# Self-attention layer: q and k of each head in contiguous blocks of 128 positions, with only the three causal blocks computed

## The edit

In the self layer (`own_kv`) the twelve part DMAs no longer write the stacks. They write a landing tile with the old interleaved order of positions, of which there is one for q and one for k; two VectorE copies per batch (`move`, 48 partitions x 4096 bf16 each, in slots 10 and 11) then bring it into the stacks with each head's 128-position halves contiguous. `moved` frees the landing tile for the next batch's DMAs and lets the maxima start. The layer takes the causal form: twelve `max` units in place of sixteen, eight `exp` units of up to four heads each, and masks of 128 x 128. Within a half the positions are permuted, and the mask table, the layout of v, and the writes of `full`, `vT` and `oT` follow that order. The split maximum is now transposed by TensorE, copied by ScalarE and sent by two DMAs of ScalarE's queue, where there were six of SyncE's.

```diff
-    i = np.arange(SEQ)
-    tok = (i % 16) * 16 + i // 16
-    hide = np.where(tok[None, :] > tok[:, None], HIDDEN_SCORE, 0)
-    put("head_mask_q", hide.reshape(2, 128, SEQ).transpose(1, 0, 2).reshape(128, -1))
-    put("head_mask_k", hide.T.reshape(2, 128, SEQ).transpose(1, 0, 2).reshape(128, -1))
+    place = (p % 8) * 16 + p // 8
+    hide = np.where(place[None, :] > place[:, None], HIDDEN_SCORE, 0)
+    put("head_tri_q", hide)
+    put("head_tri_k", hide.T)
...
-    causal = layer == "cross1"
+    causal = layer != "cross0"
...
         fill[ROWS] += [("v_flat", 2, 0), ("stack", 2, 1)]
+        fill[10].append(("move", 2, 0))
+        fill[11].append(("move", 2, 1))
...
-    USES = {"proj": 1, "rows": 0 if own_kv else 1, "norm": 1, "v_rows": 1, "oT": 1, "y": 0 if own_kv else 1}
+    USES = {"proj": 1, "rows": 1, "norm": 1, "v_rows": 1, "oT": 1, "y": 0 if own_kv else 1}
...
+            landing = [sb(f"{which}_landing", [48, HEADS, SEQ], BF16) for which in "qk"]
...
-        PEAK_DMAS = 16 * (6 if own_kv else 1)
+        PEAK_DMAS = 16 * (2 if own_kv else 1)
         v_in, values_ready = sem("v_in"), sem("values_ready")
+        moved = sem("moved")
...
         def heads_of(stack, p, h, lo, n):
 
             if own_kv:
-                first = HEADS * lo + h
-                return stack[:, p, :, :].rearrange("p a n -> p (a n)")[:, first:first + HEADS * (n - 1) + 1:HEADS]
+                return by_half(stack, p)[:, lo // 128, h, :]
             return stack[:, p, h, lo:lo + n]
+
+        def by_half(stack, p):
+
+            return stack[:, p, :, :].rearrange("p a n -> p (a n)").rearrange("p (q h c) -> p q h c", q=2, h=HEADS)
...
                     if what == "stack":
-                        if n == 0 and (s[0] is not None or s[1] >= TURN):
+                        if own_kv:
+                            if n == 0 and not_first(s):
+                                sp.wait_ge(moved, after(s, 2, 0))
+                                sp.sem_inc(passed_sp, 1)
...
-                            sp.dma_start(q_stack[8 * i:8 * i + 8, b, :, :], part[:, c, 0, :]).then_inc(stack_in[b], 16)
-                            sp.dma_start(k_stack[8 * i:8 * i + 8, b, :, :], part[:, d, 1, :]).then_inc(stack_in[b], 16)
+                            to_q = landing[0][8 * i:8 * i + 8] if own_kv else q_stack[8 * i:8 * i + 8, b, :, :]
+                            to_k = landing[1][8 * i:8 * i + 8] if own_kv else k_stack[8 * i:8 * i + 8, b, :, :]
+                            sp.dma_start(to_q, part[:, c, 0, :]).then_inc(stack_in[b], 16)
+                            sp.dma_start(to_k, part[:, d, 1, :]).then_inc(stack_in[b], 16)
...
-                    elif what == "parts" and own_kv:
-
-                        sp.wait_ge(peak_ready, after(s, 1, 1))
-                        for n in range(3):
-                            row = q_stack[96 + n:97 + n, b, :, :].rearrange("o a n -> o (a n)")
-                            for q in range(2):
-                                sp.dma_start(row[:, 128 * HEADS * q:128 * HEADS * (q + 1)], peak_part[:, b, q, n, :])\
-                                   .then_inc(peak_in[b], 16)
...
-                    if own_kv:
-                        out = out.rearrange("p (b r h) -> p b h r", b=2, h=HEADS)
-                        src = src.rearrange("p (b h r) -> p b h r", b=2, h=HEADS)
...
                         if n == 2:
                             if not_first(s):
                                 act.wait_ge(v_in, after(s, 16, 0))
-                            act.activation(vT[:], misc[:, 0:SEQ], ACT.Identity, bias=w["bias"][:, 2:3]).then_inc(v_ready, 1)
+                            act.activation(vT[:].rearrange("p (r h q) -> p h q r", r=8, h=HEADS),
+                                           misc[:, 0:SEQ].rearrange("p (h q r) -> p h q r", h=HEADS, q=2),
+                                           ACT.Identity, bias=w["bias"][:, 2:3]).then_inc(v_ready, 1)
                             act.wait_ge(v_ready, after(s, 1, 1))
                             act.sem_inc(misc_free, 1)
                         else:
-                            act.activation(full[:, n, :], misc[:, 0:SEQ], ACT.Identity, bias=w["bias"][:, n:n + 1])\
+                            act.activation(full[:, n, :].rearrange("p (q h r) -> p h q r", q=2, h=HEADS),
+                                           misc[:, 0:SEQ].rearrange("p (h q r) -> p h q r", h=HEADS, q=2),
+                                           ACT.Identity, bias=w["bias"][:, n:n + 1])\
                                .then_inc(misc_free, 1)
...
-                    elif what == "rows" and not own_kv:
+                    elif what == "rows":
                         act.wait_ge(misc_full, m(1))
                         act.activation(peak_rows[:, b, :], misc_b[0:48, :], ACT.Copy).then_inc(misc_free, 1)
                         act.wait_ge(misc_free, m(2))
-                        act.dma_start(q_stack[96:99, b, :, :], peak_rows[:, b, :]).then_inc(peak_in[b], 16)
+                        if own_kv:
+                            for half in range(2):
+                                act.dma_start(by_half(q_stack, b)[96:99, half], peak_rows[:, b, 128 * half:128 * half + 128])\
+                                   .then_inc(peak_in[b], 16)
+                        else:
+                            act.dma_start(q_stack[96:99, b, :, :], peak_rows[:, b, :]).then_inc(peak_in[b], 16)
...
-                            act.activation(oT[:, b, :, :], misc[:, 0:SEQ].rearrange("p (j r) -> p j r", r=16), ACT.Copy)\
+                            act.activation(oT[:, b, :, :].rearrange("p j (q r) -> p j q r", q=2),
+                                           misc[:, 0:SEQ].rearrange("p (q j r) -> p j q r", q=2, j=16), ACT.Copy)\
...
+                    elif what == "move":
+
+                        if n == 0:
+                            if s[0] is not None or s[1] >= TURN:
+                                dve.wait_ge(probs_free, after((s[0], s[1] - TURN), NEXP, NEXP + RING))
+                            dve.wait_ge(stack_in[b], after_turn(s, STACK_DMAS, STACK_DMAS))
+                        stack = (q_stack, k_stack)[n]
+                        out = stack[0:48, b, :, :].rearrange("p a n -> p (a n)").rearrange("p (g j r) -> p g j r", g=32, j=16)
+                        dve.tensor_copy(out, landing[n][:].rearrange("p j (g r) -> p g j r", g=32)).then_inc(moved, 1)
...
-                                first = HEADS * 128 * kh + h
-                                ins = nc.tensor.transpose(misc[:, c:c + 8], v_flat[:, first:first + HEADS * 127 + 1:HEADS], ident[0:8, 0:8])
+                                first = 2 * h + kh
+                                ins = nc.tensor.transpose(misc[:, c:c + 8], v_flat[:, first:first + 32 * 127 + 1:32], ident[0:8, 0:8])
...
-                            pe.wait_ge(stack_in[b], after_turn(s, STACK_DMAS, STACK_DMAS))
+                            if own_kv:
+                                pe.wait_ge(moved, after(s, 2, 2))
+                            else:
+                                pe.wait_ge(stack_in[b], after_turn(s, STACK_DMAS, STACK_DMAS))
...
```

More of the change, by code:

```diff
@@ L36 @@
                      ("earlier", EXPERTS * EXPERTS), ("inv_freq", 1), ("rot_sign", 1),
-                     ("tri_q", 128), ("tri_k", 128), ("head_mask_q", 2 * SEQ), ("head_mask_k", 2 * SEQ), ("seg_mask", A_KEYS)):
+                     ("tri_q", 128), ("tri_k", 128), ("head_tri_q", 128), ("head_tri_k", 128), ("seg_mask", A_KEYS)):
     TABLE[_name] = (sum(c for _, c in TABLE.values()), _cols)
@@ L120, in prepare @@
     c1["tri_q"], c1["tri_k"] = tri("tri_q"), tri("tri_k")
-    own["mask_q"] = keep("head_mask_q", [128, 2, 512], BF16)
-    own["mask_k"] = keep("head_mask_k", [128, 512], BF16)
+    own["tri_q"], own["tri_k"] = tri("head_tri_q"), tri("head_tri_k")
     chip["seg_mask_b"] = seg_mask_b = keep("seg_mask_b", [128, 4, A_KEYS], BF16)
@@ L330, in _ @@
                 ins.then_inc(tern_ready, 1)
-                for dst, src in ((c1["tri_q"], "tri_q"), (c1["tri_k"], "tri_k"), (seg_mask_b, "seg_mask")):
+                for dst, src in ((c1["tri_q"], "tri_q"), (c1["tri_k"], "tri_k"), (own["tri_q"], "head_tri_q"),
+                                 (own["tri_k"], "head_tri_k"), (seg_mask_b, "seg_mask")):
                     for i in range(4):
                         dve.tensor_copy(dst[:, i, :], mask_of[src])
[L334 to L337, removed]
                 qkv = raw_qkv[:].rearrange("p (j f) -> p j f", j=16)
@@ L853, in attention_layer @@
         o = sb("o", [128, TURN, 2, D])
+        peak_rows = sb("peak_rows", [48, TURN, SEQ], BF16)
         if own_kv:
+            landing = [sb(f"{which}_landing", [48, HEADS, SEQ], BF16) for which in "qk"]
             vT = sb("vT", [128, SEQ])
@@ L863, in attention_layer @@
             v_all = sb("v_all", [128, TILES, D])
-            peak_rows = sb("peak_rows", [48, TURN, SEQ], BF16)
             oT = sb("oT", [128, TURN, SEQ])
@@ L922, in do @@
```

(6 more changed lines are left out.)

## What the kernel has to compute

```python
qkv = jnp.einsum('bse,ef->bsf', inputs, qkv_kernel) + qkv_bias     # inputs = layernorm(x)
qkv_heads = qkv.reshape(b, heads, s, -1)                           # (8, 16, 256, 24)
q, k, v = jnp.split(qkv_heads, 3, axis=-1)                         # 8 features each
scale = 1.0 / np.sqrt(2.0 * hidden)
qk = jnp.einsum('bhse,bhte->bhst', q, k) * scale
mask = jnp.triu(jnp.full((s, s), -jnp.inf, dtype=jnp.float32), k=1)
attn = jax.nn.softmax(qk + mask, axis=-1)
out = jnp.einsum('bhst,bhte->bhse', attn, v).reshape(b, s, e)      # x = x + out
```

## Baseline

| what | before |
|---|---|
| time, median of 3 runs | 1888.33 us (1884.43 to 1894.84) |
| span of the profiled execution | 1887.1 us |
| granted TensorE clock, mean over the span | 0.790 |
| PE busy | 1463.2 us, 78% |
| PEld busy | 833.0 us, 44% |
| DVE busy | 812.4 us, 43% |
| ACT busy | 682.4 us, 36% |
| POOL busy | 367.2 us, 19% |

### Profiler output for the unedited kernel

One profiled execution on the slowest core, in us unless ns is written; L12 is line 12 of the kernel. 1 busy time (PEld: TensorE's weight loads), 2 busy tenths in 40 slices (PEclk: granted clock), 3 DMA queues, 4 the chain that ended last, 5 costly groups with the idle time before them and its releaser, 6 DMA issues. The chain is left out here.

```text
span 1887.1 us, 27059 instructions
## 1 busy us (share of the span) xinstructions
PE 1463.2 (78%) x9209; PEld 833.0 (44%) x9209; DVE 812.4 (43%) x2075; ACT 682.4 (36%) x1468; POOL 367.2 (19%) x451
## 2 busy tenths in 40 slices
PE   2699999638788747999757999999996367777465
PEld 1376776414344425666523334333332244454233
DVE  7476765324335256666522122222221243433565
ACT  1266666213333346777511221222212122323121
POOL 0477787111101032111210000000000110100100
PEclk9799999768989978999955566676667577877687
DMA  4200000031321130000012220222200223221000
GB/s 121 19 2 0 0 0 2 23 34 18 30 23 20 16 89 1 1 0 1 0 20 20 21 21 11 21 20 21 22 4 6 39 25 29 27 25 18 1 1 22
DMA packets 81036, 36.44 MB, mean 19 GB/s; under 512 B 30217, under 2 KB 77888, under 8 KB 80832
## 3 DMA queue, kind: packets, MB, share of 16 engines
q1 hardware_dynamic: 80144, 35.06, 14.9%
q10 hardware_dynamic: 816, 0.39, 0.2%
HBM read 12.83 MB, written 1.05 MB: 7 GB/s over the span
## 5 line engine op out<-in xcount | busy, mean ns | idle before, releaser
L1034 ACT ACTIVATE cross_probs<-cross_scores_exp 128x1024 f32<-128x1024 f32 (+1 forms) x128 | 117.3, 918 | 287.3 <-PE cross_scores_exp L1231 148.3
L1094 DVE TENSOR_REDUCE cross_peak<-cross_scores_max 128x2 f32<-128x512 f32 (+1 forms) x224 | 146.0, 685 | 142.9 <-PE cross_scores_max L1198 141.3
L1094 DVE TENSOR_REDUCE self_peak<-self_scores_max 128x2 f32<-128x512 f32 x128 | 88.5, 691 | 234.7 <-PE self_scores_max L1198 234.7
L1198 PE MATMUL self_scores_max<-k_stack,q_stack 96*128 96x256 bf16 x256 | 142.0, 644 | 0.0
L1220 PE MATMUL self_scores_exp<-q_stack,k_stack 128*128 128x256 bf16 x256 | 140.6, 639 | 0.0
L1034 ACT ACTIVATE self_probs<-self_scores_exp 128x1024 f32<-128x1024 f32 x64 | 65.6, 1025 | 199.3 <-PE self_scores_exp L1220 199.3
L1584 DVE TENSOR_TENSOR moe_h_low<-moe_h,moe_h_high 128x512 fp32r<-128x512 f32 x128 | 88.1, 689 | 75.7 <-ACT moe_h_high L1572 75.2
L516 POOL TENSOR_TENSOR seg_swapped<-seg_swapped,table 128x256 f32<-128x256 f32 x128 | 100.0, 781 | 66.5 <-DVE seg_swapped L622 66.5
L564 ACT ACTIVATE seg_probs<-seg_scores,seg_neg_peak 128x80 f32<-128x80 f32 x256 | 80.5, 327 | 81.5 <-DVE seg_neg_peak L625 81.5
L968 POOL TENSOR_TENSOR cross_full<-cross_term 128x256 f32<-128x256 f32 x32 | 23.2, 725 | 397.5 <-DVE cross_term L1089 397.5
L1569 ACT ACTIVATE moe_h<-moe_h,b 128x512 f32<-128x512 f32 x128 | 84.7, 662 | 38.2 <-PE moe_h L1616 33.1
(11 more groups left out here) (379 smaller groups left out, 3068.1 us busy)
## 6 DMA issues: line engine op xcount, KB each, us to landing
q_stack<-cross_part SPq DMA_DIRECT2D x96, 64.0 KB
k_stack<-cross_part SPq DMA_DIRECT2D x96, 64.0 KB
moe_raw<-in_L_ffn_W SPq DMA_DIRECT2D x16, 256.0 KB, 3.1
q_stack<-self_part SPq DMA_DIRECT2D x48, 64.0 KB
k_stack<-self_part SPq DMA_DIRECT2D x48, 64.0 KB
self_yT<-self_oT SPq DMA_DIRECT2D x128, 8.0 KB
seg_w_qkv<-in_L_attn_W_qkv SPq DMA_DIRECT2D x1, 1536.0 KB
self_v_flat<-self_vT SPq DMA_DIRECT2D x8, 128.0 KB
```

Source lines behind the costliest of these rows:

```text
L1034: act.activation(probs[:, n % RING, 0:cols], p2[n % 2][:, 0:cols], ACT.Exp, scale=score_scale).then_inc(exp_done, 1)
L1094: dve.reduce_max(peak[:, b, qh, h:h + nh], p1[n % 2][:].rearrange("p (h k) -> p h k", h=nh), AX.X)\
L1198: ins = mm(heads[:, i, k0:k0 + wide], lhs, heads_of(k_stack, b, h0 + i, k0, wide)[0:96], start=False, stop=(i == nh - 1 and k0 + wide == k ...
```

## Expected

With TensorE no longer the bound, a latency chain paces the self layer: 223.5 + 15 + 32 = 270 us instead of 424. With the ends, about 157 us less was summed: 1730 us, range 1688 to 1780.

## On the chip

New time over old: 0.9187, so faster.

| | before | after |
|---|---|---|
| time, median of 4 runs each | 1888.56 us | 1733.97 us |
| ratio after/before, 95% interval | | 0.9187, 0.9161 to 0.9213 |
| span of the profiled execution | 1887.1 us | 1736.1 us |
| granted TensorE clock, whole span | 0.790 | 0.825 |
| the self layer, from its first statistics to its last addition to x | 938.1 to 1461.5: 523.4 us | 942.7 to 1309.5: 366.8 us |

The layer is 156.6 us shorter, about as much as the kernel (154.6 us between the medians). The two profiled executions differ by 151.0 us, because what stands outside the layer took 5.6 us longer in the kernel after. The ends of the maxima's stretch are read to within 0.4 us: the last mask's matmul starts at 1400.9 before and at 1268.2 after.

What follows compares the result with a forecast made beforehand.

Steps and rivals of the forecast that it cites:

- TensorE bound the layer: Self layer before: TensorE sets the pace, busy 403.2 of the maxima's 423.7 us, with score matmuls alone making 283 us.
- A chain of latencies would bound the layer after: Self layer's maxima after: latencies, not TensorE, set the pace; base is cross1's 223.5 us for eight batches.
- The price of the copies: New VectorE copies between landing and first maximum: up to 5.5 us each, 4 us a batch on the path, 32 us.
- The filling and the transposes of v: Self layer's maxima: v's transposes, absent in cross1, and denser filling slots add an estimated 15 us to cross1's stretch.
- a batch could not fall far below 30 us: Self layer's batch period: the single landing tile keeps it from falling far below 30 us.
- The ends: Self layer's first and last batch: the shorter last gives some 6 us back, the first pays 5 to 10 us for copies.
- The way to the other side: Strided copies of 16 us or more, serial with landing, make batches exceed 53 us; kernel about 1910 us; slower's chance 0.03.

## Afterwards

### Why the prediction was right, and where its sum was not

**The main cause is that each head's positions became contiguous in the operands of the score matmuls.** Before, they lay 16 bf16 elements, 32 bytes, apart, and 512 columns took TensorE 0.91 to 0.93 us; contiguous they take 0.42 us at TensorE's low clock and 0.23 us at its high one. With the three causal blocks kept but the heads spaced by 16 again, the kernel took 1820.49 us, ratio 0.9667 (0.9614 to 0.972) to the kernel before; with the heads contiguous but all four blocks computed it took 1759.62 us, ratio 0.9317 (0.9287 to 0.9347); with both it takes 1733.97 us, 0.9187 (0.9161 to 0.9213). So contiguous heads without the left-out block give 0.068 of the 0.081, and the block adds 0.013 to that; taken first, the block gives 0.033 and contiguity adds 0.048. Both variants kept the landing tile and its copies, and neither sent the split maximum over SyncE's queue as the kernel before did; that step was not measured by itself. The two gains overlap: once TensorE is no longer the bound, less work for it brings less.

**TensorE bound the layer: right.** In the stretch of the row maxima it was busy for 403.2 of 423.7 us before, and is for 174.3 of 284.8 us after. The score matmuls that the prediction named, 283 us together, fell to 86 us.

The trace says that the spacing and not the clock made them slow: a spaced column took 1.8 ns at a granted clock of 0.50 and of 1.00 alike. Nor was it the number of weight loads: 512 spaced columns took 0.93 us as two matmuls of 256 and, in the run with three blocks and spaced heads, 0.96 us as four of 128, both at the low clock. A contiguous column does go by the clock, 0.82 ns at 0.50 and 0.45 ns at 1.00, and the mean over the stretch rose from 0.61 to 0.76; that rise has a part in the gain that no run set apart. The Trainium skill, "SBUF — State Buffer", section "Door 1: The DMA port swizzle (why `[64,N]` ≈ `[32,N]`)", says that memory is read in lines of 16 bytes and that an access which crosses to a new line pays a penalty. By that rule every element of the old layout crosses, and one in eight of the new; the trace agrees in direction, with 0.91 against 0.23 us for 512 columns at the high clock. Spacings between these two were not tried.

**A chain of latencies would bound the layer after, as it does in cross1, the causal layer behind it: right in kind.** The prediction took the 223.5 us of cross1's maxima for eight batches as the base. TensorE idles for 110.5 us of the stretch after. The largest wait, 38.3 us for the split maximum's DMA, is one that cross1 has as well, with 42.9 us in the same execution.

**The price of the copies: the term was mis-sized.** By the reduction's 1.35 ns for an element the prediction allowed up to 5.5 us for a copy of 4096 elements and put 4 us a batch on the path, 32 us. A copy took 1.22 us, 0.30 ns for an element, and the pair 2.4 us, 19 us for eight batches. That a copy sits on the path was right: with each copy made twice a batch took 41.0 us in place of 38.4, 2.6 us more for 2.4 us of added copies. A reduction that reads PSUM in f32 was no measure for a bf16 copy within SBUF.

The Trainium skill, "VectorE: DVE Perf Modes", section "Mode 4×_2P — both tricks at once", says that a one-source copy of 16-bit elements in steps of one, with source and destination in SBUF, runs at four elements a cycle; with that page's 0.96 GHz and fixed part of some 150 cycles an estimate is 4096 / 4 / 0.96 + 156 = 1223 ns. The trace agrees with 1219 ns, though the pattern is one of runs of 8 elements.

**The filling and the transposes of v, 15 us: the term was too small, and its cause was missed.** Over cross1's 223.5 us the stretch took 61.3 us more. The copies are 19 of them, so 42 us stand where 15 were allowed. The prediction saw that the copies come between landing and maxima, but not that VectorE, waiting for the landing at slot 10, holds up the second normalisation in slot 13, and with it the transposes of v. From there two legs lead back to the next landing: over `oT` and SyncE's sixteen `yT` issues of 12.5 us, behind which the next part DMAs queue, and over TensorE's first maxima to the projections that make these parts. In the batch that was looked at, the first leg ended only 2 to 3 us later than the second. That closes a loop of 38.4 us from batch to batch. With the copies moved behind the normalisation, and nothing else changed, a batch took 34.7 us, the stretch 255.7 us and the kernel 1701.32 us, ratio 0.9015 (0.8992 to 0.9038). So 29.1 us of the stretch came from that order alone. What is left over cross1 is 32.2 us, and less 19 us for the copies, if they weigh the same there, that is 13 us, near the 15 allowed. The prediction also warned that a batch could not fall far below 30 us and charged that to the single landing tile; no run came below 34.7 us and none tested the tile, while the order on VectorE made 3.7 of the 38.4 us.

**The ends: mis-sized on the other side.** The stretch was forecast 154 us shorter and became 138.9 us shorter. The last batch was to give 6 us back and gave 20.0 us (61.0 to 41.0), since its exponentials' matmuls were spaced too: with three blocks and spaced heads the same end took 53.6 us; the first was to pay 5 to 10 us and paid 2.3. The forecast also named 157 us as the sum of terms that add up to about 152 (154 + 6 - 8). The layer's 156.6 us lie so near because these misses cancel: 15 us too much in the stretch, some 20 us too little at the ends.

**The way to the other side**, copies of 16 us or more each that make the kernel slower, was off by a factor of 13: a copy took 1.22 us.

### What to carry to other kernels

Ask of every matmul operand how far apart its consecutive elements lie: rearranging once by a cheap bf16 copy within SBUF (2.4 us a batch) took a column of the score matmuls from 1.8 ns to 0.45 ns at the high clock, and to 0.82 ns at the low one. When a wait for a DMA is put into an engine's program, look at what stands behind it in that order, and follow those results round to the DMA itself: here moving two copies by three slots was worth a further 0.017 of the kernel. Price an operation by a row of the same engine, type and memory; another operation's nanoseconds per element were off by more than four times.

### What was not expected of the hardware

- The cost of a spaced column didn't depend on TensorE's clock: 0.93 us at the low level and 0.91 us at the high one for 512 columns, while 512 contiguous columns took 0.42 us at the low level and 0.23 us at the high one. With spaced heads and three blocks TensorE was busy for 87% of the stretch and its mean granted clock there was 0.51, so almost always the low level; with contiguous heads it was busy for 61% and the clock was 0.76.
- A DMA issue occupied SyncE's queue about as long for each of the sizes here: 0.61 to 0.69 us for a 64 KB part, 0.61 us for the 128 KB of v, and a median of 0.63 us for 8 KB, with 12.5 us for sixteen of them. Of a batch of 38.4 us, some 22 us were spent issuing.
- Weight loads of spaced operands were slower as well: 153 to 158 ns in the mean for 128 columns before and with three blocks and spaced heads, 112 ns with contiguous heads. These means mix both levels of the clock; the shortest loads took 142 ns spaced and 95 ns contiguous.
